# Last attention unit: scores ordered ahead of value products, numerators divided in place by a matmul of repeated denominators

## The edit

In the order of steps, set 2 of unit 7's scores moves ahead of unit 6's value products, and sets 4 and 5 move ahead of unit 7's first value product. The transposition and projection of the second query pair (`U` 1, `F` 1) now take only its first 12 heads (96 rows, `TH`), which are known earlier, and leave the PSUM accumulation open; `F` 1 and `F` 0 stand ahead of the last value product. Unit 7 has no `T` any more. In its place `B` multiplies the copied numerators by a 128x128 matrix of zeros and ones (`sumof`), so that every row gets its head's denominator; VectorE takes the reciprocal of all 128x256 of them and multiplies the numerators where they stand. `E` projects these with `ctail`, the last 32 rows of the projection spread to the 32-row spacing, with zeros between, into the bank that `F` 1 left open, and VectorE adds the sum to the tokens. `ctail` is cleared by GpSimd early on and loaded by four small DMAs; `sumof` is made by GpSimd late in the kernel.

```diff
--- before.py
+++ after.py
@@ -88,7 +88,7 @@
 KZ = 3
 
 
-MISC = "VYKMTU"
+MISC = "VYKMTUB"
 MB = 6
 
 LEAD_MB = (6, 7, 6, 7, 4, 5, 6, 7, 4, 5, 4, 7, 5, 6, 4)
@@ -126,9 +126,9 @@
             steps += [("S", u, 5)]
         steps += ends[u:u + 1]
     u = UNITS - 1
-    return steps + [("S", u, 0), ("S", u, 1)] + [("P", u - 1, i) for i in range(len(PARTS))] + \
-        [("O", u - 1, 0), ("S", u, 2), ("S", u, 3), ("T", u - 1, 0), ("P", u, 0), ("S", u, 4), ("S", u, 5), ("P", u, 1),
-         ("U", 0, 0), ("P", u, 2), ("F", 0, 0), ("O", u, 0), ("T", u, 0), ("U", 1, 0), ("F", 1, 0)]
+    return steps + [("S", u, 0), ("S", u, 1), ("S", u, 2)] + [("P", u - 1, i) for i in range(len(PARTS))] + \
+        [("O", u - 1, 0), ("S", u, 3), ("S", u, 4), ("S", u, 5), ("T", u - 1, 0), ("P", u, 0), ("U", 1, 0), ("P", u, 1),
+         ("U", 0, 0), ("F", 1, 0), ("F", 0, 0), ("P", u, 2), ("O", u, 0), ("B", u, 0), ("E", 1, 0)]
 
 
 STEPS = late_steps()
@@ -256,7 +256,9 @@
         kz = [kz0[:, :, :], kz12[:, 0, :, :], kz12[:, 1, :, :]]
         junk, mx = sb("junk", [P, GH, KW]), sb("mx", [P, 2, 2, GH])
         nm = sb("nm", [P, 2, 2, GH, 32], F32R)
-        rd = sb("rd", [P, 2, 2 * GH])
+        rd, lastn = sb("rd", [P, 2, 2 * GH]), sb("lastn", [P, PW])
+        ctail, sumof = sb("ctail", [P, D]), sb("sumof", [P, P])
+        TH = (HG - 1) * GH * HD
 
         free = experts[:, :, :].rearrange("p e n -> p (e n)")
         pT = free[:, 0:8 * 512].rearrange("p (u q) -> p u q", u=8)
@@ -276,7 +278,8 @@
         rank_ready, rank_ps, rows_ready, kz_copied = sem("rank_ready"), sem("rank_ps"), sem("rows_ready"), sem("kz_copied")
         shift_ps, shift_sb, shifted = sem("shift_ps"), sem("shift_sb"), sem("shifted")
         twice_ready, strided_ready = sem("twice_ready"), sem("strided_ready")
-        w_ps, w_used = sem("w_ps"), sem("w_used")
+        w_ps, w_used, lastn_ready = sem("w_ps"), sem("w_used"), sem("lastn_ready")
+        tail_clear, ctail_in, sumof_ready = sem("tail_clear"), sem("ctail_in"), sem("sumof_ready")
 
         var_ready, root_ready = sem("var_ready"), sem("root_ready")
         ln_ready, xn_ready, xno_ready, gsum_ready = sem("ln_ready"), sem("xn_ready"), sem("xno_ready"), sem("gsum_ready")
@@ -355,6 +358,10 @@
                 if e == 3:
                     sp.dma_start(rcount[:, :], a["rcount"]).then_inc(rcount_in, 16)
             sp.dma_start(pack1[:, :], a["pack1"]).then_inc(pack1_in, 16)
+            sp.wait_ge(tail_clear, 1)
+            for r in range(GH):
+                sp.dma_start(ctail[32 * r:32 * r + HD, :],
+                             a["pack1"][TH + r * HD:TH + (r + 1) * HD, pack1_at["cproj"]]).then_inc(ctail_in, 16)
 
             def layer1(wk, kind, g, i):
 
@@ -460,7 +467,8 @@
                     normalised[g] = (w_used, g + 1)
                 elif kind == "U":
                     misc_full(act, wk)
-                    S.activation(oT[:, g, :], bank[wk.misc()][:, 0:PW], ACT.Copy).then_inc(m_used[wk.misc()], 1)
+                    rows = slice(0, D if g == 0 else TH)
+                    S.activation(oT[rows, g, :], bank[wk.misc()][rows, 0:PW], ACT.Copy).then_inc(m_used[wk.misc()], 1)
 
             normalised, wk = {}, Walk()
 
@@ -608,6 +616,7 @@
                 G_.tensor_tensor(W1l[e], experts[:, e, 0:2 * HF], W1h[e].bitcast(F32),
                                  ALU.subtract).then_inc(w1l_ready, 1)
 
+            G_.memset(ctail[:, :], 0.0).then_inc(tail_clear, 1)
             root(LN1[0], 1)
             low(0)
             root(LN1[1], 2)
@@ -719,6 +728,8 @@
                     pool.wait_ge(m_used[wk.misc()], wk.of_bank() + 1)
                     G_.tensor_tensor(x[:, 0:NO, :], x[:, 0:NO, :], shift[:, :].unsqueeze(1).broadcast_to([P, NO, D]),
                                      ALU.add).then_inc(shifted, 1)
+                    G_.tensor_copy(sumof[:, :].rearrange("p (r e) -> p r e", r=GH),
+                                   ident[:, HD::32].unsqueeze(2).broadcast_to([P, GH, 32])).then_inc(sumof_ready, 1)
 
             wk = Walk()
             wk.run(layer1, EARLY_STEPS)
@@ -1003,7 +1014,12 @@
                     V.tensor_tensor(on[:, 2 * p:2 * p + 2, heads * GH * HD:(heads + 1) * GH * HD]
                                     .rearrange("p t (r e) -> p t r e", r=GH),
                                     sums[:, :, :, 0:HD], inv.broadcast_to([P, 2, GH, HD]), ALU.mult).then_inc(used, 1)
-                elif kind == "F":
+                elif kind == "B":
+                    misc_full(dve, wk)
+                    V.reciprocal(lastn[:, :], bank[wk.misc()][:, 0:PW]).then_inc(lastn_ready, 1)
+                    dve.wait_ge(lastn_ready, 1)
+                    V.tensor_tensor(lastn[:, :], onum[:, g % 2, :], lastn[:, :], ALU.mult).then_inc(lastn_ready, 1)
+                elif kind == "E" or kind == "F" and g == 0:
                     tiles = slice(2 * g, 2 * g + 2)
                     dve.wait_ge(f_ps, g + 1)
                     dve.wait_ge(shifted, 1)
@@ -1228,6 +1244,7 @@
                     for t in range(2):
                         last = pe.transpose(half[:, tiles[t]], onum[:, g % 2, tiles[t]], ident)
                     last.then_inc(w_ps, 1)
+                    normalised[g] = (w_used, g + 1)
                 elif kind == "Y":
                     lo, hi = CHUNKS[0] if i == 0 else (CHUNKS[1][0], NO)
                     if i == 0:
@@ -1237,16 +1254,31 @@
                         last = mm(o[:, tiles[t - lo]], xn2T[:, tiles[t]], G[:, :])
                     last.then_inc(m_ps, 1)
                 elif kind == "U":
-                    pe.wait_ge(*normalised[UNITS - PAIRS + g])
+                    pe.wait_ge(*normalised[UNITS - PAIRS if g == 0 else UNITS - PAIRS - 1])
+                    rows = slice(0, D if g == 0 else TH)
                     for t in range(2):
-                        last = pe.transpose(o[:, tiles[t]], on[:, 2 * g + t, :], ident)
+                        last = pe.transpose(o[rows, tiles[t]], on[:, 2 * g + t, rows], ident)
                     last.then_inc(m_ps, 1)
                     turned[g] = (m_used[wk.misc()], wk.of_bank() + 1)
                 elif kind == "F":
                     pe.wait_ge(*turned[g])
                     pe.wait_ge(a_used, 2 * GH * UNITS)
+                    rows = slice(0, D if g == 0 else TH)
                     for t in range(2):
-                        last = mm(bank[AB[g][0]][:, tiles[t]], oT[:, g, tiles[t]], w1["cproj"])
+                        last = mm(bank[AB[g][0]][:, tiles[t]], oT[rows, g, tiles[t]], w1["cproj"][rows, :], t == 0, g == 0,
+                                  skip_group_check=True)
+                    if g == 0:
+                        last.then_inc(f_ps, 1)
+                elif kind == "B":
+                    pe.wait_ge(sumof_ready, 1)
+                    pe.wait_ge(on_ready, UNITS)
+                    mm(o[:, 0:PW], sumof[:, :], onum[:, g % 2, :]).then_inc(m_ps, 1)
+                elif kind == "E":
+                    pe.wait_ge(ctail_in, 16 * GH)
+                    pe.wait_ge(lastn_ready, 2)
+                    for t in range(2):
+                        last = mm(bank[AB[g][0]][:, tiles[t]], lastn[:, tiles[t]], ctail[:, :], False, True,
+                                  skip_group_check=True)
                     last.then_inc(f_ps, 1)
 
             def project(o, at, high, low):
```

## The computation

```python
xn = _layernorm(x)
x = x + _L1_attn_ref(xn, c_attn_w, c_attn_b, c_proj_w, c_proj_b) + _L1_ffn_ref(xn, ...)

def _L1_attn_ref(hidden_states, c_attn_w, c_attn_b, c_proj_w, c_proj_b):
    qkv = hidden_states @ c_attn_w + c_attn_b          # 16 heads of 8
    q, k, v = split_heads(...)
    # keys of a block of 64: every 4th token of the batch (strided) and the block's own (local)
    w = einsum('bhnqd,bhnkd->bhnqk', fq, fk) * scale + fmask
    w = softmax(w, axis=-1)
    o1 = einsum('bhnqk,bhnkd->bhnqd', w, fv)
    ...
    return attn_out @ c_proj_w + c_proj_b
```

## Where the time went without the edit

| | |
|---|---|
| time, median of 3 runs | 150.68 us (150.5 to 151.4) |
| the profiled execution's own time | 149.88 us |
| its span on the slowest core (cores: 146.9 to 148.0) | 148.0 us |
| busy share of the span: TensorE matmul / weight load | 91% / 80% |
| busy share: VectorE, ScalarE, GpSimd | 67%, 57%, 32% |
| granted TensorE clock, mean of the span, by core | 0.969 to 0.977 |
| from 136.4 to 142.2 us: TensorE, ScalarE, VectorE busy | 5.62, 4.06, 0.43 of 5.80 us |
| from 142.2 to 146.0 us: TensorE, ScalarE, VectorE busy | 2.05, 0.76, 1.22 of 3.80 us |

### Its profile

One profiled execution on the slowest core, in us unless ns is written; L12 is line 12 of the kernel. 1 busy time (PEld: TensorE's weight loads), 2 busy tenths in 40 slices (PEclk: granted clock), 3 DMA queues, 4 the chain that ended last, 5 costly groups with the idle time before them and its releaser, 6 DMA issues.

```text
span 148.0 us, 3132 instructions; the slowest of 8 cores (146.9 to 148.0 us)
## 1 busy us (share of the span) xinstructions
PE 135.3 (91%) x1091; PEld 118.2 (80%) x1091; DVE 99.5 (67%) x346; ACT 84.7 (57%) x180; POOL 47.4 (32%) x80
## 2 busy tenths in 40 slices
PE   6978999999999999999975997999999998989971
PEld 4757998988999999999944996878787877678631
DVE  0567988895655678765557889768795959592121
ACT  3045877465418453347957455858676874738640
POOL 8441360691679702000676144020510213000000
PEclk9999999999999999999999569999999999999999
DMA  3999970000000000077039112012003000000001
GB/s 124 234 261 315 324 292 9 0 2 0 4 0 2 0 4 0 0 213 213 7 96 319 53 35 52 4 41 48 4 2 86 4 0 0 0 4 0 0 20 55
DMA packets 3395, 10.47 MB, mean 71 GB/s; under 512 B 650, under 2 KB 1276, under 8 KB 2996
## 3 DMA queue, kind: packets, MB, share of 16 engines
q1 hardware_dynamic: 3072, 10.17, 23.2%
q10 hardware_dynamic: 308, 0.10, 0.3%
HBM read 5.75 MB, written 0.26 MB: 41 GB/s over the span
## 4 chain that ended last, share of the span: by engine, by line
PE 62%; DVE 17%; ACT 5%; DMA 5%; POOL 4%; issue 4%; SPq 1%; DVEq 0%; ACTq 0%; POOLq 0%
PE banks L1027 60%; DMA experts<-experts_dram 5%; DVE junk L970 4%; DVE actT L886 2%; DVE kz L948 2%; POOL ln L604 1%; DVE zs L825 1%; ACT experts L450 1%; PE banks L1229 1%; ACT W1s L405 1%; POOL W1s L608 1%; DVE gt L813 1%; ACT hp L432 1%; DVE carry L827 1%; POOL zl L630 1%
## 5 line engine op out<-in xcount | busy, mean ns | idle before, releaser
L970 DVE CUSTOM_DVE_ANT_0 junk<-banks,mask 128x384 f32<-128x384 f32 x64 | 31.6, 553 | 3.0 <-PE banks L1027 2.6
L528 ACT ACTIVATE sil<-banks,pack 128x384 f32<-128x384 f32 (+1 forms) x32 | 16.9, 527 | 20.5 <-PE banks L1027 20.5
L1027 PE MATMUL banks<-xh,W1s 128*128 128x384 f32 (+1 forms) x128 | 25.4, 320 | 1.3 <-POOL W1s L608 1.1
L450 ACT ACTIVATE experts<-banks 128x512 f32<-128x512 f32 x32 | 18.2, 598 | 9.1 <-PE banks L1027 9.0
L886 DVE SCALAR_TENSOR_TENSOR actT<-banks,pack,sil 128x384 f32<-128x384 f32 (+1 forms) x32 | 17.2, 548 | 7.0 <-ACT sil L528 6.7
L1027 PEld LDWEIGHTS banks<-xh,W1s 128*128 128x128 f32 x128 | 19.5, 190 | 1.9 <-ACT xh L413 1.5
L1027 PE MATMUL banks<-experts,actT 128*128 128x128 f32 x160 | 20.4, 276 | 0.0
L1027 PEld LDWEIGHTS banks<-experts,actT 128*128 128x128 f32 x160 | 19.4, 191 | 0.2 <-issue 0.2
L871 DVE SCALAR_TENSOR_TENSOR x_tok<-banks,w,x_tok 128x128 f32<-128x128 f32 x40 | 11.8, 345 | 4.5 <-PE banks L1027 3.8
L1027 PE MATMUL banks<-xl,W1s 128*128 128x384 f32 (+1 forms) x64 | 14.6, 309 | 0.0
L608 POOL TENSOR_TENSOR W1s<-experts,W1s 128x512 fp32r<-128x512 f32 x7 | 9.1, 1307 | 16.0 <-ACT W1s L405 16.0
(11 more groups left out here) (212 smaller groups left out, 249.6 us busy)
## 6 DMA issues: line engine op xcount, KB each, us to landing
experts<-experts_dram SPq DMA_DIRECT2D x8, 384.0 KB, 11.9
W1s<-kz SPq DMA_DIRECT2D x1, 1536.0 KB, 7.0
W1s<-W1s SPq DMA_DIRECT2D x1, 1536.0 KB, 7.0
pack<-pack_dram SPq DMA_DIRECT2D x1, 1028.0 KB, 15.0
W1s<-ks SPq DMA_DIRECT2D x8, 78.0 KB
pack<-pack_dram SPq DMA_DIRECT2D x1, 578.5 KB, 10.3
x_tok<-x_dram SPq DMA_DIRECT2D x1, 320.0 KB, 5.0
rcount<-rcount_dram SPq DMA_DIRECT2D x1, 320.0 KB, 12.4
```

What stands on the lines that cost most here:

```text
L450: S.activation(pT[:, n % 8, :], bank[score_bank(n)[0]], ACT.Exp, bias=e_["otherm"] if PARTS[i // 2] == "other" else 0.0).then_inc(p_ready, 1)
L528: S.activation(sil[:, u % 2, 0:n], bank[2 * (u % 2)][:, 0:n], ACT.Silu, bias=b1[:, j, e:e + 1]).then_inc(sil_ready, 1)
L970: V.tensor_tensor_reduce(junk[:, 2 * (n % 2) + m, :].rearrange("p (k n) -> p k n", k=3), scores[:, :, m * P:(m + 1) * P], mask1[:, tile, : ...
L1027: return pe.matmul(o, l, r_, start=first, stop=last, **k)
```

## A guess before measuring

TensorE, nearly always busy until the last value product, then a serial chain bound the last ten microseconds. A 1.1 us slip less 0.25 gave about 0.8 us, taken as 0.7: 151.4 us, range 150.4 to 152.4.

## Measured

The edit cost 1.5% of the run time.

The changed kernel took 153.02 us (median of 4 runs, 152.69 to 153.16) against 151.04 us (150.5 to 151.48) for the kernel before in the same comparison: a ratio of 1.0146, 95% interval 1.0112 to 1.0181. It is slower by about 2 us, where 0.7 us was forecast; the time lies above the forecast range of 150.4 to 152.4. In some executions the cores of one die run at a lower clock and the kernel takes longer; the times and spans given from here on leave those executions out. Averaged over all cores and runs, the span of a core is 149.96 us in the changed kernel (4 runs) and 148.07 us in the kernel before (13 runs of the later comparison, median 151.04 us again), a difference of 1.89 us; the averages of single runs scatter by 0.2 to 0.5 us within a kernel.

The account below looks back on a forecast made before the run.

Parts of the forecast that it names:

- the reciprocal over 256 columns: VectorE, behind the denominators' matmul in the final chain: taken at 0.42 us, the price of the same-shape final add.
- a last value product that starts 1.1 us later: TensorE at the kernel's end: 1.5 us of work comes first, some 0.4 us of waits hidden, so about 1.1 us slip.
- a shorter serial chain behind it: From the last value product's copy to the last projection: 1.85 us in place of 2.09, a gain of 0.25 us.
- the strongest way to a clear loss: The 256-column reciprocal costs, say, 1.5 us, giving 152.5 us; slower by over 1% had chance 0.16.
- work put ahead: Second pair's transposition and two projections on TensorE before the last value product: 1.5 us.
- waits hidden: Scores moved ahead fill TensorE's waits: 0.18 us before the last value product, about as much before unit 6's, some 0.4 together.
- the two projections: TensorE, now ahead of the last value product: 0.71 us with latency, about 0.57 by issue, 1.14 for both.
- the second pair's early transposition: TensorE, now ahead of the last value product: 0.44 us at most, nearer 0.37 by issue.
- The early clear and loads of the spread projection rows: Early in the kernel, by GpSimd and DMA: they lie in waiting time and cost nothing.

## Afterwards

### Why the prediction was wrong on the size, and where it was right

**The main cause of the loss is the reciprocal over 256 columns.** The forecast was a loss of 0.7 us, from a last value product that starts 1.1 us later and a shorter serial chain behind it; the direction was right, and the size was not. The reciprocal takes 1.76 us on that chain, where the forecast had 0.42, the price of an addition of the same shape. With a copy of the same shape in its place, the end of the kernel became 1.33 us shorter (13.58 to 12.25 us in the stretch from the last unit's addition into `qm` to the last addition), the average span of a core 1.37 us shorter, and the time could not be told from that of the kernel before: ratio 1.001 (0.9972 to 1.0049) against 1.0146 (1.0112 to 1.0181) for the change. The failed step is that term of the sum: with 1.76 in place of 0.42 the same sum gives 152.7 us instead of 151.4, where 153.02 was measured. Its mechanism had been named as the strongest way to a clear loss, at 1.5 us and 152.5 us, with a chance of 0.16 for any loss of over 1%; that is what happened, at 1.76 us and 153.02 us.

The trace of the kernel before could have told it. Its VectorE groups by form have these rows (busy us, mean ns of one, idle before):

```profile
L1003 DVE TENSOR_TENSOR experts<-banks,rd 128x64 f32<-128x64 f32 x8 | 1.8, 224 | 0.3
...
L1010 DVE TENSOR_TENSOR x_tok<-x_tok,banks 128x256 f32<-128x256 f32 x2 | 0.8, 422 | 5.0 <-PE banks L1027 5.0
```

Beside them a reciprocal of 8 columns took 208 ns. The multiplications of 64 columns took 224 ns and the additions of 256 columns 422 ns, all from PSUM, and (422 - 224) / 192 is 1.03 ns a column, so that 8 columns of an ordinary operation come to about 224 - 56 x 1.03 = 166 ns. The reciprocal's excess of 42 ns over 8 columns is 5.25 ns a column on top of the ordinary 1.03, together 6.3 ns; from 208 ns at 8 columns that makes an estimate of 208 + 248 x 6.3 = 1770 ns at 256. Each nanosecond of error in the small excess moves it by some 30 ns. Measured between the two sizes of reciprocal it is (1757 - 208) / 248 = 6.2 ns a column, six times an ordinary column. The forecast took the whole price from another operation, although the 208 ns at 8 columns held the column price. The Trainium skill's page "VectorE: DVE Perf Modes", in "First, the fixed hardware budget", says that the reciprocal is done by an iterative divide with a repeat count of 8. The page gives no time for it, and the runs show the price and not the steps of the divide.

**The rest of the new chain was sized right.** Apart from the reciprocal the chain behind the last value product was forecast 0.25 us shorter. With a copy in the reciprocal's place it measured 4.11 us where the kernel before has 4.35: 0.24 shorter. So dividing where the numerators stand does remove steps, as forecast, but with the reciprocal the chain is 5.45 us.

**The slip of the last value product was right in sum, partly by luck: two terms that were both too small offset each other.** Forecast was 1.1 us later, from 1.5 us of work put ahead less 0.4 us of waits hidden; measured 1.03 (from 7.10 to 8.13 us into that stretch). But the scores' new order alone, put into the kernel before, brought 0.70 us rather than 0.4: besides the hidden waits, scores and value products that stand in longer rows took less time each. And the work ahead cost 1.73 us rather than 1.5: moving the two projections behind the denominators' matmul gave back 1.18 us (1.14 was forecast), and the remaining 0.55 is the second pair's early transposition, forecast at 0.37. (The last value product lies 6.95 us into the stretch with the projections moved, 6.40 with the scores' new order alone.) The transposition itself takes 0.36 us, as forecast, from its start to that of the next row (140.83 to 141.19). But it stands between two value products, which together with it take 1.55 us from the start of the first to the transposition behind them (140.21 to 141.76 in the changed kernel), where the two in a row took 1.01 without it (140.44 to 141.45 with the new order alone): parted, they cost some 0.13 more, and about 0.05 is a later start of the transposition.

**One cost was not forecast at all.** While VectorE takes the reciprocal and multiplies, TensorE has nothing to do for 2.40 us. On four of eight cores of the profiled execution the granted clock fell from 1.00 to 0.50 in that wait or just behind it, and the last projection took 1.11 to 1.20 us instead of 0.68. With four extra matmuls beneath the reciprocal it took 0.68 us on all eight.

The account of the change, on a core with the clock at full speed: the last value product later, +1.03; the chain at ordinary column prices, -0.24; the reciprocal above the ordinary price, +1.34; together +2.13 us, with 0.4 to 0.5 more on a core with the lowered clock. The measured difference of the medians is 1.98 us, and that of the average spans 1.89. The early clear and loads of the spread projection rows were forecast to cost nothing; no run tried them alone. The sum is already above the measured difference, so nothing points to a cost, but a few tenths could hide in the scatter.

So the two halves of the change pull apart. The scores' order by itself shortened the stretch by 0.70 us (10.75 against 11.45 us on all eight cores; 150.41 us in one run against 151.04); the new division, with the steps that it puts ahead of the last value product, gave more than that back.

### What to carry to other kernels

Price an operation by its own column rate: where a trace has it at one small size only, subtract what an ordinary operation of that size takes, divide what is left by the columns, and add that to the ordinary column price. Spreading denominators to every numerator trades a few short steps for a reciprocal on each element; turned to few columns (8 here, 208 ns) the division is cheap. On an engine that hardly waits, work put ahead of a critical step delays it by about its full length; here the same two projections cost 1.18 us there, and beneath the reciprocal the chain behind the value product stayed at 5.45 us.

### What the runs showed of the hardware

The idle time of TensorE ahead of the last projection went with how often its clock was lowered, over the eight cores of each profile: 0.47 us of idle (the kernel before, and the new order of the scores alone), no core; 0.68 us (extra matmuls beneath the reciprocal), none; 1.07 us (a copy for the reciprocal), one; 1.51 us (projections beneath the reciprocal), two; 2.40 us (the change), four. Each is one execution, so the counts between none and four are a trend and no more. In the lowered state four float32 matmul records of 128 columns took up to 1.20 us, at full clock 0.68. How a core comes to be one of those, with the same idle time as its neighbours, these runs do not tell.

A reciprocal of VectorE from PSUM took 208 ns at 8 columns and 1757 ns at 256; a copy of 256 columns from PSUM took 425 ns, and a multiplication of 256 columns from SBUF 426 ns.

Not expected either: scores issued three sets in a row took 0.27 us a set, and two in a row 0.33, with value products and a transposition between the groups.
